# Reading each x tile of a bilinear interaction as two transfers, of 112 and of 16 rows

### What is the reference?

```python
# feature_emb: (2048, 32, 64) f32, bilinear_W: (496, 64, 64) f32, 496 = 32*31/2 pairs (i < j)
i_idx, j_idx = jnp.triu_indices(nf, k=1)
v_i = feature_emb[:, i_idx, :]
v_j = feature_emb[:, j_idx, :]
proj = jnp.einsum('bpd,pde->bpe', v_i, bilinear_W)
return proj * v_j
```

### What does the change do?

Each x tile is loaded by two transfers that SyncE issues one after the other, rows 0 to 111 and rows 112 to 127. Both count up the tile's semaphore, and its two readers wait for 32 in place of 16. Nothing else is changed.

```diff
+    X_ROWS = [(0, 112), (112, ROWS)]
...
             def load_x(t):
-                sp.dma_start(x_sb[:, t].rearrange("b f d -> b (f d)"), x_v[t, :, :]).then_inc(x_loaded[t], 16)
+                tile = x_sb[:, t].rearrange("b f d -> b (f d)")
+                for lo, hi in X_ROWS:
+                    sp.dma_start(tile[lo:hi, :], x_v[t, lo:hi, :]).then_inc(x_loaded[t], 16)
...
                 if c == 0:
-                    act.wait_ge(x_loaded[t], 16)
+                    act.wait_ge(x_loaded[t], 16 * len(X_ROWS))
...
                 if c == 0:
 
-                    dve.wait_ge(x_loaded[t], 16)
+                    dve.wait_ge(x_loaded[t], 16 * len(X_ROWS))
```

### What did one profiled run look like?

How to read it: one execution, slowest core, us unless ns; L and a number is a source line. 1 busy time by engine, 2 the same in 40 slices (tenths; PEclk the granted TensorE clock), 3 DMA queues, 4 the chain that set the end, 5 groups by cost and what they waited for, 6 DMA issues and landing times.

```text
span 125.6 us, 1576 instructions; the slowest of 8 cores (122.2 to 125.6 us)
## 1 busy us (share of the span) xinstructions
PE 88.6 (71%) x492; PEld 76.9 (61%) x492; DVE 83.5 (67%) x131; ACT 84.7 (67%) x160; POOL 54.3 (43%) x62
## 2 busy tenths in 40 slices
PE   0002669888999599969949995999499959991000
PEld 0001358667998499959948994899399948770000
DVE  0070585777999369969982899599539986995000
ACT  4334932859999779989996899799948995500000
POOL 2002032370279808882994478467926672000000
PEclk9999999999999769999995899999859999999755
DMA  2989999999999999999999999999999999999950
GB/s 40 317 260 314 329 329 302 349 360 430 387 331 339 344 351 346 351 336 354 331 354 336 354 349 351 354 339 354 349 351 354 346 341 351 346 344 356 351 210 23
DMA packets 6344, 40.86 MB, mean 325 GB/s; under 512 B 704, under 2 KB 704, under 8 KB 5824
## 3 DMA queue, kind: packets, MB, share of 16 engines
q1 hardware_dynamic: 6336, 40.77, 95.3%
HBM read 8.26 MB, written 32.51 MB: 325 GB/s over the span
## 4 chain that ended last, share of the span: by engine, by line
PE 54%; ACT 14%; issue 8%; DMA 6%; DVE 4%; POOL 3%; DVEq 0%; SPq 0%; POOLq 0%; ACTq 0%
PE slot L326 43%; PE turn_bank L310 12%; DMA x_sb<-x 6%; DVE stage L368 4%; ACT xT L270 3%; ACT w_sb L280 3%; ACT xT L269 3%; ACT xT L267 2%; POOL x_parts L221 2%; ACT x_parts L257 2%; POOL w_sb L231 1%; DVEq L107 0%; SPq L189 0%; POOLq L230 0%; ACTq L264 0%
## 5 line engine op out<-in xcount | busy, mean ns | idle before, releaser
L368 DVE TENSOR_TENSOR stage<-slot,x_sb 128x928 f32<-128x928 f32 (+16 forms) x124 | 78.0, 685 | 19.6 <-PE slot L326 18.3
L326 PE MATMUL slot<-w_sb,xT 128*128 128x512 f32 (+9 forms) x368 | 79.8, 364 | 12.4 <-issue 6.0
L326 PEld LDWEIGHTS slot<-w_sb,xT 128*128 128x128 f32 x368 | 61.8, 205 | 20.6 <-issue 8.5
L231 POOL TENSOR_TENSOR w_sb<-w_raw,w_sb 64x864 fp32r<-64x864 f32 (+23 forms) x24 | 30.0, 1248 | 21.9 <-issue 15.0
L221 POOL TENSOR_TENSOR x_parts<-x_sb,x_parts 128x256 f32<-128x256 f32 x32 | 23.7, 745 | 27.3 <-ACT x_parts L257 25.9
L310 PE MATMUL turn_bank<-ident,x_parts 128*128 128x128 f32 x124 | 21.3, 300 | 12.4 <-POOL x_parts L221 12.3
L267 ACT CAST xT<-turn_bank 128x512 fp32r<-128x512 f32 (+1 forms) x32 | 18.2, 569 | 16.9 <-PE turn_bank L310 16.9
L310 PEld LDWEIGHTS turn_bank<-ident,x_parts 128*128 128x128 f32 x124 | 16.0, 154 | 15.5 <-issue 10.6
L280 ACT CAST w_sb<-w_raw 64x992 fp32r<-64x992 f32 (+30 forms) x31 | 19.0, 618 | 3.7 <-DMA w_raw<-w 3.1
L269 ACT CAST xT<-turn_bank 64x512 fp32r<-64x512 f32 (+1 forms) x32 | 18.2, 570 | 0.4
L270 ACT CAST xT<-turn_bank 64x512 fp32r<-64x512 f32 (+1 forms) x32 | 18.1, 565 | 0.4
## 6 DMA issues: line engine op xcount, KB each, us to landing
out<-stage SPq DMA_DIRECT2D x32, 992.0 KB, 11.1
x_sb<-x SPq DMA_DIRECT2D x4, 1024.0 KB, 13.4
w_raw<-w SPq DMA_DIRECT2D x8, 496.0 KB, 19.6
```

The source lines that it names most:

```text
L231: nc.gpsimd.tensor_tensor(low, raw, high.bitcast(fp32), ALU.subtract).then_inc(w_lo_by_pool, 1)
L326: done = nc.tensor.matmul(slot[number % SLOTS][:, m * BANK + lo:m * BANK + hi], stacked[:, h, r:r + ROWS], w_sb[c % W_CHUNKS][:, a + lo:a ...
L368: done = nc.vector.tensor_tensor(stage[:, s % STAGES, a:b].rearrange("b (p e) -> b p e", e=E), slot[number % SLOTS][:, m * BANK:m * BANK + ...
```

### How long did it take before?

| What | Value |
|---|---|
| time, median of 3 runs | 127.15 us (126.47 to 127.98) |
| time of the profiled execution | 127.4 us |
| span of its slowest core | 125.6 us (8 cores: 122.2 to 125.6) |
| PE, DVE, ACT, POOL busy | 88.6, 83.5, 84.7, 54.3 us |
| DMA queue: packet time as a share of 16 engines' span | 95.3% |
| bytes read, written by a core | 8.26 MB, 32.51 MB |
| mean rate over the span | 325 GB/s |

### Faster or slower?

The kernel now needs 2.0% more time.

The kernel became slower: 129.46 us (median of 4 runs, 129.12 to 130.49) against 127.38 us for the kernel before, run beside it (4 runs). The ratio is 1.0202, with a 95% interval of 1.0166 to 1.0239. Ratios here leave out executions in a slower state of the chip, while a median goes over all executions, so a ratio is not just the quotient of the two medians beside it. The loss is 2.1 us by the medians and 2.6 us by the ratio.

The account below looks back on a forecast made before the run. The prediction took the DMA engines to bound the kernel. It added 0.2 us for packets and subtracted a part of a possible 1.4 us gain, giving 127.0 us, with a range of 125.3 to 128.8 us.

Parts of the forecast that it names:

- the DMA engines bound the kernel: Whole kernel: DMA engines are busy from 2 us to the end, at 268, then 320, then 346 GB/s.
- a late start of compute is no loss: End of kernel: SyncE waits 9.9 us for queued stores after compute, so a small shift of compute disappears there.
- the few tenths that were thought of: Start of compute: the shift, a few tenths of a us, that the forecast expected the store queue to hide.
- four more transfers, their small packets and their issues: Load stage: 64 more small packets, 4 per engine, cost 0.1 to 0.2 us; the issues add nothing to the end.
- Seven rows and one row per engine, in place of eight: Loads of x: the sixteen engines stay evenly loaded if a transfer is spread over all of them; no cost given.
- The sum: Whole kernel: +0.2 us for packets, less a part of the possible gain, giving 127.0 us.
- The possible gain: Loads of x: fewer collisions, 4.2 MB at 346 instead of about 310 GB/s, saves 1.4 us; chance about one in four.
- The way to slower that was named: 16-row pieces on neighbouring partitions: each 0.3 to 1.0 us more, four 1.2 to 4 us, kernel about 129.0 us.
- the range: Whole kernel: forecast time between 125.3 and 128.8 us.

### Why was the prediction wrong?

**Main cause.** The DMA engines were and are the bound (95.3% of the span, before and after), and neither of the two transfers moves its rows of x as fast as one transfer of the whole tile did: from 10 to 20 us the eight cores moved 258 GB/s on average, 319 before. For transfers of 64 rows it is shown what sets the rate: the set of SBUF partitions (the 128 rows of the on-chip memory, one for each row of a tile) that one transfer covers. Two transfers of 64 rows to the lower and the upper 64 partitions ran at 211 GB/s in that stretch and took 134.3 us (ratio 1.0465); the same two transfers with the same source rows, to the even and the odd partitions, ran at 324 GB/s and took 127.25 us (ratio 0.9996). One transfer to sixteen neighbouring partitions showed 80 to 117 GB/s on one core. For 112 rows the lower rate is shown (280 GB/s from 10 to 20 us, with the last 16 rows of all tiles read ahead), and not its reason.

The Trainium skill, page "SBUF — State Buffer", section "Door 1: The DMA port swizzle", states that DMA bandwidth depends on how many of 16 ports a range of partitions reaches: all of them for 128, eight for 0 to 63 (about 218 GB/s), four for 0 to 15 (about 109 GB/s). The rates with two halves (211 GB/s) and with sixteen neighbours (80 to 117 GB/s) agree, and so does the return with alternate partitions, which reach all 16 by that map. By the same map partitions 0 to 111 reach all 16 too, which would leave the 112-row transfers at the full rate; here they ran at 280 GB/s for 319, and the measurement decides.

**How it adds up.** In the stretch from 10 to 20 us the mean rate of the eight cores was 319 GB/s before, 258 after, and 280 with 112-row transfers alone (the 16-row pieces of all tiles read ahead of them). A tile of 1.05 MB is then 1.05 / 0.319 = 3.3 us before and 4.1 us after, 0.8 us more. Its 112 rows, 0.92 MB, take 0.92 / 0.280 = 3.3 us in place of 2.9: 0.4 us more; the rest, 0.4 us, falls to the 16 rows. Four tiles make about 3.1 us, half by each piece; this is an estimate, since the stretch holds one w transfer too, and with the 16-row pieces read ahead the slow start of some cores reaches into it (from 12 to 20 us the mean is 288 GB/s there, which would make 0.3 us of the 0.4 for 112 rows).

Part of it comes back. The mean rates of the eight cores in the stretches from 2, 10, 20 and 30 us to 40 us were 270, 319, 359 and 368 GB/s before and 248, 258, 327 and 389 after. So at 40 us they are 0.9 MB behind, 2.6 us at the 350 GB/s of the stores, where 2.1 to 2.6 us were measured. With whole tiles and their last 16 rows read a second time the rates were 232, 304, 337 and 392 GB/s: 0.4 MB behind, the bytes of the second reading counted as moved, and so about half as much. That run took 2.2 us more (1.4 to 3.1), of which its added bytes are 1.5 us; all of the change's loss on top of these, 3.6 us, would lie outside. So the 16-row pieces cause a part of the loss, near half, and not the whole.

**The steps of the prediction.**

- That the DMA engines bound the kernel and that a late start of compute is no loss was right. On the slowest core ScalarE's first copy of x came at 10.53 for 9.15 us, more than the few tenths that were thought of, and yet the store queue drained for 12.1 us after the last issue, 9.9 before.
- That four more transfers, their small packets and their issues cost 0.1 to 0.2 us fits. The two transfers to alternate partitions are four more transfers as well, and took 0.9996 (0.9962 to 1.0030) of the time before, at most 0.4 us more.
- "Seven rows and one row per engine, in place of eight, keep the sixteen engines evenly loaded, if a transfer is spread over all of them" is the step that failed. The sum took from it that the rows move no slower, and had 0.2 us for packets as its only cost. The rows were spread (16 small packets for each added transfer) and the engines as busy as before, but they moved 258 for 319 GB/s, which cost 2.1 to 2.6 us. Rows were counted per engine where they should also have been placed on partitions.
- The possible gain, that seven rows an engine collide less and save 1.4 us, had the wrong sign: 112-row transfers ran at 280 GB/s, not above 319, and cost some 1.2 to 1.6 us of the load stage by the estimate above.
- The way to slower that was named, sixteen neighbouring partitions at once, is real, but was left out of the sum. It was priced at 0.3 to 1.0 us a piece, and is about 0.4 us here by the estimate above. With the upper 64 rows of each tile as four transfers of 16 neighbouring rows the kernel took 141.1 us, as four transfers of every fourth row 133.8 us: 6.8 us by the two ratios, 0.43 us for each of the 16 transfers. It is only about half of the loss: the 112 rows added about as much again, and half of the loss would have left the time inside the range, at 128.4 to 128.7 us.

**What stays open.** That partitions, not sources, set the rate is shown for 64 rows. For sixteen, neighbours cost more than every fourth row, but there the sources were moved together with the targets. For 112 rows only the lower rate is shown, not its reason. The Trainium skill, page "DMA: Bandwidth & Descriptors", section "The descriptor swizzle", states that a transfer to 128 partitions has each engine write one port. Seven rows an engine would break that pairing, but no run here tests it. Sending 112 rows to other partitions was not tried.

### What carries over to other kernels?

In a DMA-bound stretch, split a load by columns or by alternate rows rather than into blocks of rows: each transfer should cover the whole height of the partitions (of these only alternate partitions were run here, at no cost, and with source rows that lie together; splitting by columns was not run). Busy DMA engines are no proof of a full rate: put the GB/s of the stretch beside the share, and look for flat levels at a half or a quarter of the best rate seen. A split that keeps the bytes and the engines' loads the same can still lose 2 to 5 per cent, as the two splits into two transfers did here.

### What was not expected?

- Two even halves cost 4.65% and 112 with 16 rows 2.02%: the split that looks more regular is the worse one.
- A late load stage is partly given back. Behind the slow loads the rate stands at 395 to 434 GB/s on one core of the kernel with two halves, from about 27 to 41 us; before the change the same core is above 400 GB/s only from about 28 to 32 us, and later moves 346. Why the rate is higher for longer behind a slow load stage stays open.
- With two halves the cores grew apart: 126.7 to 134.1 us in one profile, 122.2 to 125.6 us before, although all do the same work.
